# Layer 0's attention: separate buffers for self- and cross-attention, columns turned by head group, another order of steps

### What is the reference?

```python
# layer 0: normalises first
q = ln(x);            x = x + mha(q, q)                    # self-attention, no mask
qc, kv = ln(x), ln(ctx)
x = x + mha(qc, kv)                                        # cross-attention
h = ln(x);            x = x + moe(h)                       # top 2 of 8 experts, exact GELU, width 512
# layer 1: normalises last
x = ln(x + attn(x, x, causal));  x = ln(x + attn(x, ctx)); x = ln(x + moe(x))
# mha / attn
scores = einsum("bqhd,bkhd->bhqk", Q, K) / sqrt(8);  out = softmax(scores) @ V;  return out @ wo + bo
```

### What was edited?

Self- and cross-attention get buffers of their own (m_raw, m_cols, o_sb, rden), and an item's number counts within its kind. Cross-attention's values are multiplied into a ring bank instead of ps_o. In layer 0's self-attention a "max" step now names its head group; the columns of a group are made and turned after its own 8 maxima, and a unit waits for the turn of its own group. Each of the key moves has a semaphore of its own. The list of steps of layer 0 (and, in details, of layer 1's self-attention) has another order: x is normalised, turned and projected ahead of the context, whose normalisation ends and whose keys and values are projected later; GpSimd begins to clear k_m once x is normalised. To make room, half of the low parts of layer 0's expert weights lie in k_st, and layer 1's second expert weights are loaded into layer 0's buffers, after layer 0's last use of them. Newton's step of the normalisations of one tile uses another instruction for the same product. Left out below are these last items and the rest of the list.

```diff
--- before.py
+++ after.py
@@ -65,13 +65,24 @@
 
 ITEMS = [(0, 0, 0), (0, 0, 1), (0, 1, 0), (0, 1, 1), (1, 0, 0), (1, 0, 1), (1, 1, 0), (1, 1, 1),
          (2, 0, 0), (2, 0, 1), (3, 0, 0), (3, 0, 1)]
-ITEM = {it: i for i, it in enumerate(ITEMS)}
+SAME_KIND = {it: [o for o in ITEMS if o[0] % 2 == it[0] % 2] for it in ITEMS}
+ITEM = {it: SAME_KIND[it].index(it) for it in ITEMS}
 FILL = 256
 
 
 def n_max(a):
 
-    return {0: 2 * HT * GH, 1: 2 * HT, 2: 2 * HALVES * GH, 3: 2}[a]
+    return {0: HT * GH, 1: 2 * HT, 2: 2 * HALVES * GH, 3: 2}[a]
+
+
+def item_before(it, n):
+
+    return SAME_KIND[it][ITEM[it] - n] if ITEM[it] >= n else None
+
+
+def max_groups(it):
+
+    return [it + (g,) for g in range(2)] if it[0] == 0 else [it]
 
 
 def n_units(a):
...
 ORDER = """
-    resid 0 0; resid 0 1; norma sa; normb sa; norma ctx; normb ctx; normc sa; turn sa; normc ctx; kproj 0 1 0;
-    turn ctx; kproj 0 0 0; qproj 0 1 0; kproj 0 1 1; maskr; qproj 0 0 0; ckproj 0; vproj 0; kproj 0 0 1; qproj 0 0 1;
-    qproj 0 1 1; max 0 0 1 *6; max 0 0 0 *16; max 0 0 1; mcols 0 0 0; max 0 0 1; mt 0 0 0; max 0 1 0 *2; unit 0 0 0;
-    max 0 0 1 *2; unit 0 0 0; max 0 0 1 *2; unit 0 0 0; max 0 0 1; unit 0 0 0; max 0 1 0 *2; unit 0 0 0; max 0 1 0;
-    max 0 0 1; av 0 0 0; max 0 0 1 *2; unit 0 0 0; max 0 1 0; mcols 0 0 1; unit 0 0 0; max 0 1 0 *2; av 0 0 0;
-    mt 0 0 1; unit 0 0 0; max 0 1 0 *2; av 0 0 0; max 0 1 0; unit 0 0 1; max 0 1 1; max 0 1 0; unit 0 0 1; max 0 1 0;
...
+    resid 0 0; resid 0 1; norma sa; normb sa; normc sa; turn sa; maskr; norma ctx; normb ctx; turn ctx1; kproj 0 0 0;
+    kproj 0 0 1; qproj 0 0 0; qproj 0 0 1; qproj 0 1 1; qproj 0 1 0; kproj 0 1 0; max 0 0 0 0; kproj 0 1 1; vproj 0;
+    max 0 0 0 0 *5; max 0 0 0 1; max 0 0 1 1; max 0 0 0 0 *2; max 0 0 0 1; mcols 0 0 0 0; max 0 0 0 1 *2; wsplit;
+    max 0 0 1 0; mt 0 0 0 0; max 0 0 0 1 *2; max 0 0 1 0; unit 0 0 0; max 0 0 0 1; max 0 0 1 0; unit 0 0 0;
+    max 0 0 0 1; max 0 0 1 1; wsplit; unit 0 0 0; mcols 0 0 0 1; max 0 0 1 0 *2; av 0 0 0; mt 0 0 0 1; max 0 0 1 0;
+    unit 0 0 0; max 0 0 1 0; unit 0 0 0; max 0 0 1 0; max 0 0 1 1; unit 0 0 0; max 0 1 0 0; max 0 0 1 1;
+    mcols 0 0 1 0; unit 0 0 0; max 0 1 0 1; av 0 0 0; mt 0 0 1 0; max 0 1 0 1; max 0 0 1 1; unit 0 0 0; unit 0 0 1;
+    max 0 0 1 1; max 0 1 0 1; max 0 0 1 1; av 0 0 0; max 0 0 1 1; max 0 1 0 0; unit 0 0 1; max 0 1 0 0; unit 0 0 1;
+    max 0 1 0 1; mcols 0 0 1 1; max 0 1 0 0; av 0 0 0; oev 0 0 0; max 0 1 0 0; unit 0 0 1; mt 0 0 1 1;
+    max 0 1 0 0 *2; normc ctx; unit 0 0 1; max 0 1 0 0; max 0 1 1 0; mcols 0 1 0 0; av 0 0 1; unit 0 0 1;
...
@@ -150,12 +166,17 @@
     return {s: i for i, s in enumerate(s for s in PLAN if s[0] in kinds)}
 
 
+def in_ring(s):
+
+    return s[0] in RING_KINDS or s[0] == "av" and not is_self(s[1])
+
+
 ORD = {}
 for _k in {s[0] for s in PLAN}:
     ORD.update(numbered(_k))
 
 EARLY = [("kproj", 0, 0, 0), ("kproj", 0, 0, 1), ("qproj", 0, 0, 0), ("kproj", 0, 1, 0)]
-RING = {s: i for i, s in enumerate(s for s in PLAN if s[0] in RING_KINDS and s not in EARLY)}
+RING = {s: i for i, s in enumerate(s for s in PLAN if in_ring(s) and s not in EARLY)}
 WIDE = numbered("unit", "fc1")
 WIDE_STEPS = list(WIDE)
 SPLIT = numbered("kproj", "qproj", "ckproj")
...
         v_aug = sb("v_aug", [128, NT, H, 32])
         vc_aug = [sb(f"vc_aug{L}", [SE, H, 32]) for L in range(2)]
-        m_raw = [sb(f"m_raw{i}", [128, HT, 2, GH]) for i in range(2)]
-        m_cols = sb("m_cols", [128, HT, 2, 128], f32r)
+        m_raw = [[sb(f"m_raw{k}{i}", [128, HT, 2, GH]) for i in range(2)] for k in range(2)]
+        m_cols = sb("m_cols", [128, 2, HT, 2, 128], f32r)
         P = [sb(f"P{i}", [128, 2, S]) for i in range(PRING)]
-        o_sb = [sb(f"o_sb{i}", [128, HT * 128]) for i in range(2)]
-        rden = [sb(f"rden{i}", [128, HT * GH * 2]) for i in range(2)]
+        o_sb = [[sb(f"o_sb{k}{i}", [128, HT * 128]) for i in range(2)] for k in range(2)]
+        rden = [[sb(f"rden{k}{i}", [128, HT * GH * 2]) for i in range(2)] for k in range(2)]
         a_tok = sb("a_tok", [128, NT, 128])
         aT = sb("aT", [128, S])
         w_raw = [sb(f"w_raw{i}", [128, F]) for i in range(RAW)]
...
         xhat_ready, hi_ready, res_ready, mlo_ready = sem("xhat_ready"), sem("hi_ready"), sem("res_ready"), sem("mlo_ready")
         kcm_ready, mcols_ready = sem("kcm_ready"), sem("mcols_ready")
-        zeros_ready, k_moved = [[sem(f"{n}{gp}") for gp in range(2)] for n in ("zeros_ready", "k_moved")]
+        zeros_ready = [sem(f"zeros_ready{gp}") for gp in range(2)]
+        k_moved = [[sem(f"k_moved{gp}{j}") for j in range(GH)] for gp in range(2)]
         qzero_ready = sem("qzero_ready")
         wide_written, wide_done, av_done, o_ready = sem("wide_written"), sem("wide_done"), sem("av_done"), sem("o_ready")
         w1_loaded = [sem(f"w1_loaded{i}") for i in range(RAW)]
...
@@ -400,10 +428,10 @@
             pool.affine_select(out=ident[:, :], in_=ident[:, :], compare_op=ALU.not_equal, fill=1.0, base=0,
                                pattern=[[-1, 128]], channel_multiplier=1).then_inc(ident_ready, 1)
             pool.memset(ctxT[:, :, :], 0.0)
-            pool.memset(m_cols[:, :, :, :].bitcast(f32), 0.0).then_inc(pads_ready, 1)
+            pool.memset(m_cols[:, :, :, :, :].bitcast(f32), 0.0).then_inc(pads_ready, 1)
             pool.memset(vc_aug[0][:, :, :], 0.0)
-            pool.wait_ge(xhat_ready, ORD["normc", "ctx"] + 1)
-            for gp in (1, 0):
+            pool.wait_ge(xhat_ready, ORD["normc", "sa"] + 1)
+            for gp in (0, 1):
                 for g in range(2):
                     pool.memset(k_m[:, 2 * gp + g, :, :].bitcast(f32), 0.0).then_inc(zeros_ready[gp], 1)
             pool.memset(v_aug[:, :, :, :], 0.0)
...
@@ -551,10 +583,15 @@
                 elif s[0] == "oev":
                     it = s[1:]
                     i, w = ITEM[it], 128 * q_tiles(s[1])
-                    act.wait_ge(av_done, ORD[("av",) + it + (n_av(s[1]) - 1,)] + 1)
-                    if i >= 2:
-                        wait_written(act, ("otr",) + ITEMS[i - 2])
-                    act.activation(o_sb[i % 2][:, 0:w], ps_o[:, 0:w], ACT.Identity).then_inc(o_ready, 1)
+                    av = ("av",) + it + (n_av(s[1]) - 1,)
+                    if is_self(s[1]):
+                        act.wait_ge(av_done, SELF_AV[av] + 1)
+                    else:
+                        wait_written(act, av)
+                    if item_before(it, 2):
+                        wait_written(act, ("otr",) + item_before(it, 2))
+                    src, read = (ps_o, o_ready) if is_self(s[1]) else (bank_of(av), signals(av)[1])
+                    act.activation(o_sb[it[0] % 2][i % 2][:, 0:w], src[:, 0:w], ACT.Identity).then_inc(read, 1)
                 elif s in LOGS:
 
                     n = s[1:]
...
                         wait_done(pe, ("qproj", a, h, gp))
                         if not is_self(a):
                             pe.wait_ge(kcm_ready, GH * (ORD["ckproj", a // 2] + 1))
                     q0 = queries(a, h).start
                     if is_self(a):
-                        t, g, j = m // (2 * GH), m // GH % 2, m % GH
+                        t, g, j = (m // GH, s[4], m % GH) if a == 0 else (m // (2 * GH), m // GH % 2, m % GH)
                         if a == 0:
-                            if m == 0:
-                                pe.wait_ge(k_moved[gp], 16 * GH)
+                            if m < GH:
+                                pe.wait_ge(k_moved[gp][j], 16)
                             pe.matmul(bank[:, :], q[a][:, 2 * gp + g, q0 + t * 128:q0 + (t + 1) * 128],
                                       k_m[:, 2 * gp + g, j, :], start=True, stop=True).then_inc(bank_written, 1)
                         else:
...
@@ -687,13 +724,14 @@
                         pe.matmul(ps_fill[:, :], ident_r[:, :], ident_r[:, :].unsqueeze(1).to_broadcast([128, 2, 128]),
                                   start=True, stop=True)
                 elif s[0] == "mt":
-                    a, h, gp = s[1:]
+                    a, h, gp = s[1:4]
                     nt = q_tiles(a)
                     pe.wait_ge(mcols_ready, ORD[("mcols",) + s[1:]] + 1)
-                    for g in range(2):
+                    groups = s[4:] if a == 0 else range(2)
+                    for i, g in enumerate(groups):
                         for t in range(nt):
-                            c = (g * nt + t) * 128
-                            ins = pe.transpose(bank[:, c:c + 128].bitcast(f32r), m_cols[:, t, g, :], ident_r[:, :])
+                            c = (i * nt + t) * 128
+                            ins = pe.transpose(bank[:, c:c + 128].bitcast(f32r), m_cols[:, a % 2, t, g, :], ident_r[:, :])
                     ins.then_inc(bank_written, 1)
                 elif s[0] == "unit":
 
...
@@ -701,7 +739,9 @@
                     t = WIDE[s]
                     nq = 128 * q_tiles(a)
                     qs = queries(a, h)
```

(108 more changed lines are left out.)

17 lines of the change are left out of this document (8 added, 9 removed).

### Where does the old version spend its time?

The page is one execution under the profiler, slowest core; times in us unless marked ns, Lnnn a source line. Parts: engine busy times, 40 slices in busy tenths (PEclk is TensorE's granted clock), DMA queues, the critical chain, the costliest instruction groups (busy, mean ns, idle before and its releaser), DMA issues. The chain is left out here.

```text
span 254.7 us, 4848 instructions; the slowest of 8 cores (250.2 to 254.7 us)
## 1 busy us (share of the span) xinstructions
PE 226.4 (89%) x1784; PEld 183.3 (72%) x1784; DVE 153.7 (60%) x497; ACT 124.2 (49%) x247; POOL 44.7 (18%) x67
## 2 busy tenths in 40 slices
PE   5688898999999997798999999999968988787991
PEld 5576345766676755465999999999757768666991
DVE  4428998998866397585461162764498613535225
ACT  3069001657778836438734554852106842325740
POOL 2099586710000031001000100000000151001000
PEclk9979655999999999979899999999999999999998
DMA  7923865500000003000030033460100000000000
GB/s 156 272 67 82 177 227 165 176 3 1 3 0 3 0 3 106 0 0 3 0 107 1 3 127 122 151 178 32 53 1 3 0 3 0 0 3 1 4 0 10
DMA packets 7391, 14.28 MB, mean 56 GB/s; under 512 B 883, under 2 KB 1736, under 8 KB 7368
## 3 DMA queue, kind: packets, MB, share of 16 engines
q1 hardware_dynamic: 7368, 13.97, 19.3%
HBM read 12.86 MB, written 0.07 MB: 51 GB/s over the span
## 5 line engine op out<-in xcount | busy, mean ns | idle before, releaser
L539 ACT ACTIVATE P<-ps_sc 128x1024 f32<-128x1024 f32 (+2 forms) x46 | 43.6, 986 | 35.8 <-PE ps_sc L735 35.5
L985 DVE TENSOR_REDUCE m_raw<-ps_ring 128x1 f32<-128x512 f32 (+1 forms) x96 | 51.8, 594 | 5.6 <-PE ps_ring L666 2.8
L549 ACT ACTIVATE P<-ps_sc,cols 128x256 f32<-128x256 f32 (+1 forms) x96 | 33.6, 450 | 28.2 <-PE ps_sc L837 23.7
L850 PE MATMUL ps_ring<-w,P 128*128 128x128 f32 x320 | 38.1, 275 | 0.0
L850 PEld LDWEIGHTS ps_ring<-w,P 128*128 128x128 f32 x320 | 36.9, 192 | 0.2
L666 PE MATMUL ps_ring<-k_m,q 128*128 128x512 f32 x64 | 29.1, 550 | 1.8 <-DVE q L942 1.3
L1119 DVE SCALAR_TENSOR_TENSOR x<-ps_ring,comb,x 128x128 f32<-128x128 f32 x39 | 12.2, 347 | 27.5 <-PE ps_ring L850 26.4
L496 ACT ACTIVATE hi_part<-ps_ring,cols 128x256 fp32r<-128x256 f32 (+2 forms) x40 | 17.9, 518 | 17.2 <-PE ps_ring L626 8.4
L666 PEld LDWEIGHTS ps_ring<-k_m,q 128*128 128x128 f32 x64 | 13.5, 228 | 12.1 <-DVE m_raw L985 7.3
L765 PE MATMUL ps_of<-P,v_aug 128*32 128x256 f32 (+1 forms) x384 | 21.5, 349 | 0.2 <-ACT P L539 0.2
L735 PEld LDWEIGHTS ps_sc<-q,k_m 128*128 128x128 f32 x128 | 18.7, 196 | 3.9 <-ACT P L539 1.3
(11 more groups left out here) (158 smaller groups left out, 359.9 us busy)
## 6 DMA issues: line engine op xcount, KB each, us to landing
w<-in_w SPq DMA_DIRECT2D x24, 256.0 KB, 3.2
watt<-in_watt SPq DMA_DIRECT2D x4, 512.0 KB, 5.3
w_raw<-in_w SPq DMA_DIRECT2D x8, 256.0 KB, 3.4
k_m<-k_st SPq DMA_DIRECT2D x8, 128.0 KB, 2.4
rows<-in_rows SPq DMA_DIRECT2D x1, 896.0 KB, 8.6
watt<-in_watt SPq DMA_DIRECT2D x4, 128.0 KB, 5.3
w_raw<-in_mask SPq DMA_DIRECT2D x2, 256.0 KB, 8.9
x<-in_x SPq DMA_DIRECT2D x1, 256.0 KB, 3.3
```

The source lines that it names most:

```text
L539: act.activation(P[t % PRING][0:p, :, 0:w], ps_sc[t % 2][0:p, :, 0:w], ACT.Exp, scale=float(HD) ** -0.5, **hidden_keys).then_inc(wide_done, 1)
L549: ins = act.activation(dst, src, ACT.Gelu, bias=col(COL_B1 + (L * E + e) * NC + c))
L850: ins = pe.matmul(bank[:, i * 128:(i + 1) * 128], hidden(P[t % PRING], L, c)[:, i * 128:(i + 1) * 128], w, start=c == 0, stop=c == NC - 1)
L985: dve.tensor_reduce(m_raw[i % 2][:, t, g, j:j + 1], bank[:, 0:S if a == 0 else S // HALVES], AX.X, ALU.max).then_inc(bank_done, 1)
```

### How long did it take before?

| | before |
|---|---|
| time, median of 3 runs | 256.94 us (256.59 to 259.06) |
| profiled execution's own time | 256.46 us |
| its span, slowest core (4) | 254.7 us |
| spans of the cores | 250.2 to 254.7 us |
| TensorE matmul busy | 226.4 us, 89% |
| VectorE busy | 153.7 us, 60% |
| ScalarE busy | 124.2 us, 49% |
| GpSimd busy | 44.7 us, 18% |
| mean granted TensorE clock of that core | 0.943 |

### What was expected?

It took a load to hold the start, VectorE's row maxima to pace layer 0's self-attention, and TensorE to bound 51 to 70 us. Sum: 256.9 - 3.5 - 6 = 247.4 us, range 241.5 to 252.5 us.

### Did it help?

Faster: a run takes 1.0% less time than it did.

| | before | after |
|---|---|---|
| time, median of 20 runs each | 258.25 us | 255.61 us |
| ratio, 95% interval | | 0.9897 (0.9871 to 0.9923) |
| profiled execution's own time | 256.46 us | 256.07 us |
| its span (core 4, the slowest in both) | 254.7 us | 254.0 us |
| spans of the cores | 250.2 to 254.7 us | 248.9 to 254.0 us |

What follows compares the result with a forecast made beforehand.

Steps and rivals of the forecast that it cites:

- an earlier start: At the kernel's start, x normalised, turned and projected ahead of the context: VectorE begins about 4.2 us earlier, counted as 3.5 us.
- six of seven lost microseconds recovered: Layer 0's self-attention: turning columns by head group lets matmuls fill the stretch VectorE's maxima pace, recovering 6 of 7 us.
- The total of work on either engine hardly changes.: Whole kernel: total work on TensorE and VectorE stays nearly the same, given as the reason for counting 6 us recovered.
- Separate buffers and ring banks remove small waits later: Cross-attention: its own buffers, and its values in ring banks, remove small later waits; left out of the sum.
- The second layer changes little.: Layer 1: little change expected, with no term in the sum.
- The way to the other side: The clock's low spell, some 16 us before, returns holding dense work at half rate: 8 us more cost, about 261 us.

### Why was the prediction wrong?

The prediction was 256.9 - 3.5 (an earlier start) - 6 (six of seven lost microseconds recovered, by dense work in the stretch in which VectorE's maxima set the pace) = 247.4 us. The direction was right; the measured gain is 1.0%, 2.6 us of 9.5. It came from the smaller of the two terms: with x normalised behind the context's statistics again, and nothing else undone, the ratio was 0.9985 (0.9958 to 1.0012).

**The main cause of the outcome** is TensorE's granted clock. The changed kernel issues the same 1784 matmuls at a lower mean clock (0.942 over the cores for 0.954). It shortens the low spell near the start, but arrives at layer 0's cross-attention of the second query half with nothing else for TensorE to do. On the slowest core TensorE is busy for 1.55 of the 4 us from 92 to 96 us, its clock falls to 1.2 GHz at 95.3 us, and much of the dense work up to 119.2 us runs in three low spells. Keeping TensorE busy in those waits with 56 fill matmuls kept the clock at 2.4 GHz and brought the changed kernel from a ratio of 0.990 to 0.971 (251.1 us), while the same fills made the kernel before 1.5% slower. That is 1.9%, or 4.9 us, more than the change itself gained. With the fills the changed kernel is some 7.6 us faster than the kernel before, of the 9.5 us forecast. Part of what they gave lies outside the stage: on the slowest core 2.2 us of it is a spell in layer 1's self-attention that did not come, and why the fills prevented that is open.

The Trainium skill's page "TensorE: Matmul & The Clock Gate", section "Loop structure matters more than you think", says that the loop nest decides whether matmuls stay warm, and that with a long wait between them they run cold. The trace agrees that the program's waits decide, though the single waits here are short ones (1.90 us ahead of the fall): the clock of 0.91 from 92 to 96 us and 0.70 from 96 to 112 follows the waits, and is 1.00 with them filled.

Point by point:

- "VectorE could begin it about 4.2 us earlier; I count 3.5 us." VectorE did begin 4.1 us earlier (6.72 for 10.81), but the first projection moved by only 2.7 us on core 4 and by 1.5 us in the mean of the eight cores (12.7 to 11.2 us). Two things were missed. The normalised x was ready at 7.83 us, but TensorE was still in its warm-up matmuls (on the identity, issued ahead of its work) until 9.47 us, as the rows below show. And on core 3 the context had landed by 6.94 us, so there had been little wait to remove; its first projection even starts 0.3 us later (11.66 for 11.36). Normalising x behind the context's statistics again cost 0.9985 - 0.9897 of the time, so the start is worth about 2.3 us at the end (1.3 to 3.3 by the intervals): mis-sized by a third, and nearly all of the net gain.

```profile
3.71 5.76 PE L625 MATMUL ps_of<-ident 128*128 128x128 f32 x38
...
6.72 1.11 DVE L974 TENSOR_SCALAR xhat<-x,mv,rstd 128x128 f32<-128x128 f32 x4
...
9.31 0.60 PE L619 MATMUL ps_ring<-ident,xhat 128*128 128x128 f32 x4
```

- "I count 6 us of these 7 recovered." This step failed. Count as lost what is left of a stretch after TensorE's busy time multiplied by its clock. The low spell between the first maximum and the first dense units became shorter, and TensorE lost 7.6 us instead of 9.3 from the first maximum to the end of self-attention: 1.7 us recovered. The step took it that a unit starts after 8 maxima instead of 16; in the list of steps as written the first unit comes after 17 maxima instead of 26, and 5.6 us are still lost ahead of it (8.2 before). In the cross-attention that follows TensorE lost 10.9 us instead of 6.3; of these 4.6 us, 2.4 came back when fill matmuls kept the clock up. The other 2.2 stayed lost at full clock: the stretch holds less work of TensorE (17.0 us for 21.0) and still takes 25.5 us for 27.3. The lead of 11.0 us at the first unit was mostly work in another order: 47 of the 64 maxima were still to be done at that point, against 38 before, and the context's keys too.
- "The total of work on either engine hardly changes." Right for TensorE: 1784 matmuls in both, busy for 226.1 us and 226.4. VectorE has 12 instructions more and is busy for 158.5 us instead of 153.7, 3% more.
- "Separate buffers and ring banks remove small waits later, which I leave out." No run isolates them, and no gain of theirs shows: from self-attention's last values to the first expert matmul it takes 27.9 us for 27.3, although two more of cross-attention's score matmuls, the turn of its first columns and the projection of its values now come before it. With the clock kept up by fills it takes 25.5 us.
- "The second layer changes little." Wrong by up to 3.6 us on the slowest core: from the last turn of x to the turned output it takes 31.05 us for 27.41. Of this 1.4 us is work that the new order leaves for later, which the expert stage gets back (with the old order put back and the clock full, both stages together are no shorter), and 2.2 us is a low spell of the clock, which is there on five cores of eight and not on three, but is on the slowest. The kernel before has such a spell too, on three cores (28.7 to 28.8 us for 27.4), but not on its slowest; in the mean of the eight cores this stage takes 30.0 us for 27.9, so 2.1 us more.
- The way to the other side that was named, a low spell with dense work in it, is what happened, but in another stage and at a smaller price than the 8 us given to it there (4.9 us came back when fills kept the clock up).

### What carries over to other kernels?

A lead won early is kept only if every later stage can keep TensorE busy; follow it by marks (the start of the same instruction in both traces), and compare busy time multiplied by the granted clock, since the busy share alone (89% in both kernels here) does not tell the two levels apart. Work that is interleaved early is missing later as cover: where a reorder leaves a stage with little but waits and chains, look at the clock there, and fill the waits, but only those in which TensorE has nothing to do. For several cores, count a gain of the start by its mean and its slowest core, and check what else is in that engine's queue until the new, earlier time.

### What did the runs show of the hardware?

The spell in layer 1 comes and goes between cores that run the same instructions: in one execution of the changed kernel the clock from 176 to 206 us was 1.00 on cores 0, 3 and 5, 0.94 on 1 and 6, and 0.89 on 2, 4 and 7, and the spans went from 248.9 to 254.0 us. With the fills of the cross-attention stage, which ends some 60 us before that window, it was 1.00 on all eight; in the kernel before it was 0.89 on cores 2, 5 and 7 and 1.00 on the others. Why an earlier stage should decide that was not settled.

Small VectorE instructions become several times longer while GpSimd splits expert weights. In the normalisation chain that TensorE waited for, an instruction that otherwise takes 0.16 us took 1.11, and one that otherwise takes 0.17 took 0.55:

```profile
91.73 0.55 DVE L962 TENSOR_SCALAR rstd<-mv 128x2 f32<-128x2 f32 x1
92.52 1.11 DVE L969 TENSOR_TENSOR rstd<-rstd 128x2 f32<-128x2 f32 x1
93.67 0.16 DVE L970 TENSOR_TENSOR rstd<-rstd 128x2 f32<-128x2 f32 x1
```

```profile
91.65 0.61 POOL L499 CAST w_hi<-w_raw 128x512 fp32r<-128x512 f32 x1
92.34 1.27 POOL L505 TENSOR_TENSOR k_st<-w_raw,w_hi 128x512 fp32r<-128x512 f32 x1
```

They end with GpSimd's instructions, at 92.3 and 93.6 us. In the changed kernel this chain takes 3.50 us on each of the eight cores, from its first instruction (91.73 on core 4) to the normalised x (95.23), and TensorE then waits 1.90 us. In the kernel before no such GpSimd work ran beside the same chain, and it took 2.17 us, on all eight cores too:

```profile
98.06 0.17 DVE L919 TENSOR_SCALAR rstd<-mv 128x2 f32<-128x2 f32 x1
98.47 0.16 DVE L926 TENSOR_TENSOR rstd<-rstd 128x2 f32<-128x2 f32 x1
...
100.23 0.60 DVE L931 TENSOR_SCALAR xhat<-x,mv,rstd 128x128 f32<-128x128 f32 x2
```

So 1.3 us of TensorE's wait just ahead of the fall of the clock came from the split running beside the chain. That this helped the clock to fall was not tried. The Trainium skill's page "GPSIMD Engine Reference", section "1. Specifications", says that GpSimd shares its interfaces to SBUF with VectorE, with contention for VectorE instructions in a two-port performance mode or with two SBUF inputs. The TENSOR_TENSOR of 1.11 us, with two inputs in SBUF, agrees with it; in which mode the TENSOR_SCALAR ran no row here shows.
